# Moving the feed-forward and normalisation order behind layer 0's attention loop, and the query transposes of layer 1's loop

### Which function is being tuned?

```python
# layer 0
h = modulate(layer_norm(x, ln1_w, ln1_b), sh_msa, sc_msa)
x = x + g_msa[:, None, :] * attention(h, wq, wk, wv, wo, wo_b)
h = modulate(layer_norm(x, ln2_w, ln2_b), sh_mlp, sc_mlp)
h = jax.nn.gelu(h @ fc1_w + fc1_b, approximate=False) @ fc2_w + fc2_b
x = x + g_mlp[:, None, :] * h
...
# layer 1
h = _modulate(_ln(x), sh_msa, sc_msa)
qkv = (h @ w_qkv + b_qkv).reshape(B, N, 3, nh, hd).transpose(2, 0, 3, 1, 4)
attn = jax.nn.softmax(jnp.einsum('bhqd,bhkd->bhqk', q, k) * hd ** (-0.5), axis=-1)
...
hmid = jax.nn.gelu(jnp.einsum('tc,ech->eth', xf, w1) + b1[:, None, :], approximate=True)
eo = jnp.einsum('eth,ehc->etc', hmid, w2) + b2[:, None, :]
moe = jnp.einsum('te,etc->tc', cw, eo).reshape(B, N, C)
return x + g_mlp[:, None, :] * moe
```

### What was edited?

Behind layer 0's loop: `down(1)` goes ahead of the second half's up projection; the transposes of layer 1's first normalised half go ahead of `down(2)` and `down(3)`; the main part of the up projection goes ahead of its tails in both halves, the last 64 hidden features by themselves at the end; VectorE normalises that half ahead of the last columns of the modulation; GpSimd's eleven gate products of layer 1 are split 4, 4, 3 around the powers instead of 6, 5; two keep-warm matmuls move from ahead of the first projection to behind it. In layer 1's loop: `transposes_qm1(n)` goes ahead of `exp_scores1(n - 1)`.

```diff
--- before.py
+++ after.py
@@ -59,6 +59,8 @@
 PROJ_BANK = (7, 5, 3)
 UP_BANK = ((0, 1, 2), (4, 7, 2))
 DOWN_BANK = (0, 1, 3, 2)
+
+UP_ORDER = (0, 2, 1, 3)
 KQ1_BANK = (7, 6, 5, 4, 7, 7, 7, 7)
 EX1_BANK, QM1_BANK = 4, 6
 PV1_BANK, TOK1_COL = (7, 7, 0, 1), 2 * P
@@ -423,16 +425,19 @@
             rstd_of(1, 0)
             tails_normalised(1, 0)
             pool.wait_ge(ln[1]["zr"], TU)
-            for i in range(GATED0, GATED0 + 6):
+            for i in range(GATED0, GATED0 + 4):
                 gate_products(i)
             pool.wait_ge(ln[1]["zr"], TU)
             rstd_of(1, 1)
             tails_normalised(1, 1)
             pool.wait_ge(ln[1]["zr"], T)
-            for i in range(GATED0 + 6, GATED):
+            for i in range(GATED0 + 4, GATED0 + 8):
                 gate_products(i)
             rstd_of(2, 0)
             tails_normalised(2, 0)
+            pool.wait_ge(ln[2]["zr"], TU)
+            for i in range(GATED0 + 8, GATED):
+                gate_products(i)
             rstd_of(2, 1)
             tails_normalised(2, 1)
             pool.wait_ge(s["qk_ev"], 2 * T)
@@ -547,7 +552,7 @@
 
                     act.wait_ge(a0["pv"], NGRP - 2)
                 for m in range(0, NM0 - 1, 2):
-                    act.wait_ge(s["fc1_mm"], NM0 * u + (m + 2 if u else 4 + m // 2))
+                    act.wait_ge(s["fc1_mm"], NM0 * u + 3 + m // 2)
                     act.activation(hm0[:, u, m:m + 2, :], ps[:, UP_BANK[u][m // 2], :].rearrange("p (m s) -> p m s", m=2),
                                    ACT.Gelu).then_inc(s["gelu"], 1)
                 act.wait_ge(s["fc1_mm"], NM0 * (u + 1))
@@ -775,21 +780,21 @@
             residual_ffn(0)
             tile_sums(2, 0)
             tile_variance(2, 0)
-            columns(3)
-            modulation(3)
             residual_ffn(1)
             tile_sums(2, 1)
             tile_variance(2, 1)
             variance_eps(2, 0)
+            normalise(2, 0)
+            columns(3)
+            modulation(3)
+            tails(2, 0)
             residual_ffn(2)
             tile_sums(2, 2)
-            normalise(2, 0)
             tile_variance(2, 2)
             residual_ffn(3)
             tile_sums(2, 3)
             tile_variance(2, 3)
             variance_eps(2, 1)
-            tails(2, 0)
             normalise(2, 1)
             tails(2, 1)
 
@@ -1094,25 +1099,21 @@
                 last.then_inc(s["proj_mm"], 1)
 
 
+            def up_main(u, ms):
+                pe.wait_ge(ln[1]["h"], u + 1)
+                for m in ms:
+                    r = P if m < NM0 - 1 else R0
+                    mm(ps[0:r, UP_BANK[u][m // 2], SU * (m % 2):SU * (m % 2 + 1)], w1_m[:, m * P:m * P + r], hT[:, u, :],
+                       start=(m % 2 == 0), stop=False, skip_group_check=True)
+
             def up_tails(u, ms):
 
                 pe.wait_ge(ln[1]["r"], u + 1)
                 for m in ms:
                     r = P if m < NM0 - 1 else R0
                     g = RG * (m // 2)
-                    last = mm(ps[0:r, UP_BANK[u][m // 2], SU * (m % 2):SU * (m % 2 + 1)], w_tail[g:g + KT_, W_FC1 + m * P:W_FC1 + m * P + r],
-                              hR[g:g + KT_, u, :], start=(u == 1 and m % 2 == 0), stop=(u == 0), tile_position=(g, 0), skip_group_check=True)
-                    if u == 0:
-                        last.then_inc(s["fc1_mm"], 1)
-
-            def up_main(u, ms):
-                pe.wait_ge(ln[1]["h"], u + 1)
-                for m in ms:
-                    r = P if m < NM0 - 1 else R0
-                    last = mm(ps[0:r, UP_BANK[u][m // 2], SU * (m % 2):SU * (m % 2 + 1)], w1_m[:, m * P:m * P + r], hT[:, u, :],
-                              start=(u == 0 and m % 2 == 0), stop=(u == 1), skip_group_check=True)
-                    if u == 1:
-                        last.then_inc(s["fc1_mm"], 1)
+                    mm(ps[0:r, UP_BANK[u][m // 2], SU * (m % 2):SU * (m % 2 + 1)], w_tail[g:g + KT_, W_FC1 + m * P:W_FC1 + m * P + r],
+                       hR[g:g + KT_, u, :], start=False, stop=True, tile_position=(g, 0), skip_group_check=True).then_inc(s["fc1_mm"], 1)
 
             def down(t):
                 u = t // TU
@@ -1176,27 +1177,30 @@
             transpose_last_heads0(1)
             up_main(0, range(1, 2))
             project_last_heads0(1)
-            up_main(0, range(2, NM0))
+            up_main(0, range(2, NM0 - 1))
             pe.wait_ge(s["wf_in"], 48)
-            up_tails(0, (0, 2, 4, 1, 3))
+            up_tails(0, UP_ORDER)
+            up_main(0, range(NM0 - 1, NM0))
+            up_tails(0, (NM0 - 1,))
             transpose_main(1, 1)
             transpose_tails(1, 1)
             pe.wait_ge(s["gated"], GATED0)
             pe.wait_ge(s["ones_h"], 1)
             down(0)
-            up_tails(1, (0, 2, 4, 1, 3))
-            up_main(1, range(NM0))
             down(1)
+            up_main(1, range(NM0 - 1))
+            up_tails(1, UP_ORDER)
+            up_main(1, range(NM0 - 1, NM0))
+            up_tails(1, (NM0 - 1,))
+            transpose_main(2, 0)
+            transpose_tails(2, 0)
             down(2)
             down(3)
             pe.wait_ge(s["wq1_in"], 16)
             pe.wait_ge(s["wt1_in"], 16 * TU)
-            transpose_main(2, 0)
-            transpose_tails(2, 0)
-            keep_warm(7, 2)
             project_main(1, 0)
             project_tails(1, 0)
-            keep_warm(7, 2)
+            keep_warm(7, 4)
             transpose_main(2, 1)
             transpose_tails(2, 1)
             keep_warm(7, 3)
@@ -1284,9 +1288,9 @@
             for n in range(NPAIR):
                 if n + 2 < NPAIR:
                     max_scores1(n + 2)
+                transposes_qm1(n)
                 if n:
                     exp_scores1(n - 1)
-                transposes_qm1(n)
                 if n + 4 < NPAIR:
                     transposes_kq1(n + 4)
                 if n in PV1_STEP:
```

### What does the profiler show before the change?

The page is one execution under the profiler, slowest core; times in us unless marked ns, Lnnn a source line. Parts: engine busy times, 40 slices in busy tenths (PEclk is TensorE's granted clock), DMA queues, the critical chain, the costliest instruction groups (busy, mean ns, idle before and its releaser), DMA issues.

```text
span 156.6 us, 4030 instructions; the slowest of 8 cores (150.1 to 156.6 us)
## 1 busy us (share of the span) xinstructions
PE 133.7 (85%) x1167; PEld 74.7 (48%) x1167; DVE 93.8 (60%) x257; ACT 78.8 (50%) x149; POOL 62.8 (40%) x191
## 2 busy tenths in 40 slices
PE   5689986876988898879898799989987898769993
PEld 2255642332333333534445356664444576329882
DVE  0495588767699999894545252074989852242611
ACT  3422425779788788586830401216367974511400
POOL 7282878864453322234018880044078220021100
PEclk9999999999999999999999955699999999999999
DMA  4978201101011111013960002500000000000000
GB/s 87 219 167 279 84 31 38 23 19 29 17 27 29 19 25 31 17 25 90 281 65 32 26 19 75 226 2 4 0 2 0 4 0 4 0 2 4 0 2 19
DMA packets 7429, 7.93 MB, mean 51 GB/s; under 512 B 5364, under 2 KB 6154, under 8 KB 7118
## 3 DMA queue, kind: packets, MB, share of 16 engines
q1 hardware_dynamic: 7408, 7.68, 18.9%
HBM read 6.55 MB, written 0.07 MB: 42 GB/s over the span
## 4 chain that ended last, share of the span: by engine, by line
PE 46%; POOL 12%; issue 12%; DVE 11%; DMA 9%; ACT 4%; SPq 3%; DVEq 0%; POOLq 0%; ACTq 0%
DMA b_row<-in_b 6%; PE ps L1351 3%; PE ps L1051 3%; PE ps L1112 3%; DVE nmx L743 3%; PE ps L1316 3%; SPq L295 3%; PE ps L1029 3%; DMA X<-in_x 3%; PE ps L1261 3%; PE ps L885 3%; ACT arena L536 2%; PE ps L1007 2%; PE ps L910 2%; PE ps L1103 2%
## 5 line engine op out<-in xcount | busy, mean ns | idle before, releaser
L743 DVE TENSOR_REDUCE nmx<-ps 128x2 f32<-128x1024 f32 x32 | 38.3, 1220 | 6.5 <-PE ps L1007 6.2
L536 ACT ACTIVATE arena<-ps 128x512 f32<-128x512 f32 x64 | 34.8, 596 | 8.8 <-PE ps L1029 7.2
L885 PE MATMUL ps<-warm 128*128 128x512 bf16 x69 | 21.0, 408 | 2.2 <-DVE warm L678 1.6
L1051 PE MATMUL ps<-arena,vS 128*32 128x256 f32 x256 | 16.9, 384 | 1.1 <-DVE o_tok L711 0.6
L1029 PE MATMUL ps<-qmT,kqT 64*128 64x256 bf16 x128 | 12.6, 271 | 3.8 <-ACT arena L536 3.8
L365 POOL CAST qk<-nmx 128x2 bf16<-128x2 f32 x32 | 6.1, 192 | 21.2 <-DVE nmx L743 20.8
L314 POOL TENSOR_TENSOR rstd<-ve,minus_half 128x2 f32<-128x2 f32 (+1 forms) x7 | 4.9, 697 | 24.2 <-DVE ve L626 24.2
L1007 PE MATMUL ps<-kqT 64*128 64x512 bf16 x64 | 12.6, 385 | 0.7 <-DVE kqT L703 0.5
L885 PEld LDWEIGHTS ps<-warm 128*128 128x128 bf16 x69 | 6.6, 105 | 9.9 <-issue 7.3
L551 ACT ACTIVATE arena<-ps 128x512 f32<-128x512 f32 x4 | 2.3, 596 | 17.0 <-PE ps L1112 8.7
L1051 PEld LDWEIGHTS ps<-arena,vS 128*32 128x32 f32 x256 | 7.2, 109 | 7.0 <-issue 4.4
(11 more groups left out here) (175 smaller groups left out, 242.5 us busy)
## 6 DMA issues: line engine op xcount, KB each, us to landing
w<-in_w_e SPq DMA_DIRECT2D x1, 1296.0 KB, 8.5
w_m<-in_w SPq DMA_DIRECT2D x1, 1152.0 KB, 6.5
w_m<-in_ada_cols SPq DMA_DIRECT2D x1, 870.0 KB, 9.9
qmT<-qk SPq DMA_TRANSPOSE x32, 2.2
wq_m<-in_wqkv SPq DMA_DIRECT2D x2, 216.0 KB, 8.1
w_tail<-in_w_tails SPq DMA_DIRECT2D x2, 153.3 KB
arena<-in_ada_cols SPq DMA_DIRECT2D x1, 290.0 KB, 5.5
X<-in_x SPq DMA_DIRECT2D x1, 288.0 KB, 4.1
```

The lines of the kernel that those rows point to most:

```text
L536: act.activation(prob0[:, g % NPROB, 2 * (n % 2) + hh, 2 * cp:2 * cp + 2, :].rearrange("p c q -> p (c q)"), ps[:, EX_BANK + v % NEX, :], A ...
L743: v.tensor_reduce(nmx[:, k, :], ps[:, b:b + 2, :], AX.X, ALU.max, negate=True).then_inc(a0["m_max"], 1)
L885: mm(ps[:, bank, :], warm[:, 0:P], warm[:, :], start=True, stop=True)
L1051: last = mm(ps[RG * h:RG * (h + 1), PV_BANK[g], 0:SU], vS[:, hg, c, h, :], prob0[:, g % NPROB, h, c, :], start=(c == 0), stop=(c == T - 1) ...
```

### What were the times without the change?

| what | us |
|---|---|
| time, median of 3 runs | 160.15 |
| lowest and highest of the 3 | 158.35, 167.15 |
| the profiled execution, its own time | 158.18 |
| its span (slowest core, core 7) | 156.6 |
| spans of the 8 cores | 156.5, 150.1, 156.1, 150.2, 156.2, 154.4, 151.3, 156.6 |
| busy on core 7: TensorE, VectorE, ScalarE, GpSimd | 133.7, 93.8, 78.8, 62.8 |

### Faster or slower?

The changed kernel took 152.94 us (median of 4 runs, 151.68 to 156.76), against 159.31 us for the kernel before beside it.

A forecast was written before the change was run, and what follows sets the result against it. TensorE was taken to set the pace behind layer 0's loop; reordering was to save 1.2 to 1.5 us, full clock on all cores about 5 us more at one chance in three; likeliest 157.5 us, range 151.5 to 160.0.

The forecast's parts named there:

- the clock's share in the sum: TensorE, all cores: closing its small idle gaps may keep all eight at full clock, about 5 us more; chance one in three.
- the case given one chance in three: All eight cores keep full TensorE clock because the small idle gaps are closed, giving about 5 us more.
- The norm's wait behind down(1): Core 3, layer 1's first norm: 2.85 us wait hidden, down(2) and down(3) now on the path at 1.23 each, leaving 0.4 us.
- The gate products ahead of the power: Core 7, GpSimd: power waits behind six gate products; with four ahead, 0.8 us of that goes.
- Layer 1's loop: Last pair's query copy hidden, some 0.3 us, while early pairs wait for GpSimd's parts; counted as nothing.
- The sum without the clock: Norm's wait, gate products and layer 1's loop together: about 1.2 to 1.5 us gained.
- The way to a slower time: A half-clock stretch stays and a second, or exps held back by GpSimd, leads to about 162 us; slower by over 2%: 0.08.

### Why was the prediction right in direction and range, and too cautious in size?

The forecast was 157.5 us, within 151.5 to 160.0; the kernel took 152.94 us, against 159.31 us before.

**The main cause.** TensorE's stretch at half clock behind layer 0's loop lasted about 10.2 us on the slowest cores before; it became rarer, and where it was traced in a kernel that keeps the new order it lasted about 3.4 us (the changed kernel's own trace has none). Of the core spans of the kernel before, 27 of 64 had a mean clock of 0.968 or less and 14 more a mean of 0.989; after, 3 of 24 had 0.989 and none less. Spans at 0.968 or less had a median of 156.2 us and those at full clock 150.9 us, so a long stretch costs 5.3 us; after, a core at 0.989 took 151.1 us against 149.6 us with full clock. That 1.5 us rests on three spans; over all eight kernels the difference of these medians is 1.5 to 2.8 us. The time is that of the slowest of eight, and each of the eight executions behind those 64 had at least one long stretch. That the changed kernel is never down for long is not shown: in the run of 156.76 us that the count leaves out one core had 0.967 and 155.2 us, and it has no trace.

**The order behind the fall sets its length: shown.** The clock falls at 87 to 91 us, in the transposes or the first down product. Before, ten products of 17 rows came next and ran at half clock, and the clock was back only around the end of the 128-row products behind them. With those ten put behind the 128-row products, and nothing else changed, no core span of 24 was below 0.97 and the ratio to before was 0.981 (0.970 to 0.991). With the second down product put ahead of them, and nothing else changed, again none of 24 (ratio 0.986, 0.968 to 1.003). Either move is enough to take the stretches of 10 us away; the changed kernel has both. The traces bear this out on every core that fell: in all seven stretches of about 10.2 us behind layer 0's loop (five in the kernel before, two with only the gate products cut) the ten products lie inside, and in all 22 of about 3.4 us (over five kernels, each with one of the two moves or both) they do not. What it is about these ten products is open: their 17 rows, their placing side by side on groups of rows, or the time that they take were not told apart.

**The step that failed** was the clock's share in the sum. The prediction took the stretch to be all or nothing: it stays at its full cost if one core of eight falls, or it vanishes on all, at one chance in three, if TensorE's small pauses are closed. A third case, a stretch that stays and is short, was not in it. The pauses were the wrong handle for the length. With only the gate products cut from six to four a core fell with TensorE busy for 5.86 of the 6 us around it, stayed down for 10 us, and the time was 157.2 us (ratio 0.991, 0.986 to 0.995). With all of the change but that cut the pause was back, cores still fell, and each was back at full clock after about 3.4 us in the profiled execution: 154.0 to 155.7 us. The kernel before shows it too: of the 3 us from 87 us on core 6 stood still for 0.59 us and kept full clock, while core 5 fell at 87.3 us and had stood still for 0.14 of the 3 us up to 87 us.

That the time lies in the range owes something to luck. In one of the three runs counted, the fastest, no core fell, which is the case given one chance in three, but the reason given for it, the closed pauses, was not shown to be what prevents a fall. The changed kernel with layer 1's old order, the same program until behind most falls, had a mean clock under 0.994 on 12 of 32 core spans in place of 3 of 24; it took 153.5 us, although its loop is 0.4 us shorter.

The Trainium skill, page "TensorE: Matmul & The Clock Gate", section "HAM oscillation — how this bites in real kernels", ties the fall to pauses of TensorE in which it waits for data, longer than any in this stretch. The kernel with only the gate products cut fell with pauses of 0.14 us in 6 us, so here a fall came without such a pause, and the measurement decides. Two cores of the kernel with all of the change but that cut, which stood still for 1.01 and 1.15 of 3 us and kept 1.00, agree with that page of the Trainium skill.

**Smaller terms.**
- The norm's wait behind down(1), 2.85 us, is gone, and the two down products that filled it stand on the path at 1.23 us each, as forecast. The 0.4 us forecast for this was too small: from the first down product to the second half's transposes core 3 went from 14.3 to 12.8 us, 1.6 us with unrounded ends. Of it about 1.0 lies behind both the up projection and down(1) (7.12 to 6.15 us): beside the 0.4, the transposes took 0.59 in place of 0.93 us, and the projection 2.13 in place of 2.37 us. The rest, 0.4 in the up projection and 0.2 in the down products, is seen and was not taken apart.
- The gate products ahead of the power: 0.8 us forecast on core 7, and the gap between variance and power went from 0.86 to 0.15 us. With the cut alone the ratio was 0.991, which is 1.5 us, but from two runs, and the number of fallen cores is in it. On core 3 the power had not been held up before, and this term gives nothing there.
- Layer 1's loop was counted as nothing, with a gain of 0.3 us at the end and a loss at the start. It costs 0.4 us: the loop took 27.80 to 27.83 us, and with its old order put back 27.34 to 27.42. The first exps start 0.72 us later because the scores for them now stand behind a transpose that waits for GpSimd; hiding the last copy may give part of it back. The loss is half a microsecond under a gain of six.
- The sum without the clock, 1.2 to 1.5 us, came out at 1.3 us on core 3 (150.2 to 148.9), but by errors that cancel: 1.6 us from the norm in place of 0.4, nothing from the gate products in place of 0.8, and 0.3 us lost in the loop (27.52 to 27.83).
- The way to a slower time, a second stretch at half clock or exps held back pair after pair until 162 us, did not come; of it only these 0.4 us came.

**How often a core falls** is not settled. Over all eight kernels, 87 of 144 core spans had a mean clock under 0.994 with six gate products ahead of the power, and 34 of 96 with four (falls elsewhere in the kernel are in both counts). That speaks for the pause having a part in it, but the kernels were not all run side by side, and kernels that are the same program until behind most falls gave 3 of 24, 12 of 32 and 13 of 24, so a single kernel's count says little. Right ahead of every fall stand the first half's last products of 17 rows and four transposes; no run took those from there, so whether they bring the fall is untested.

### What carries over to other kernels?

When the slowest of several cores sets the time, compare its span with that of a core whose granted clock stayed full, before anything else: here 5.3 us lay between cores with a long stretch at half clock and cores without one (medians), and the change gave a core at full clock 1.3 to 2.5 us. A fall of the clock has a chance and a length, and what shortens it need not be what prevents it; here it was worth ordering the products that follow so that the ten of 17 rows come last. A reordering that starts one operand early may put a wait for a third engine in front of work that was ready, so each swap of a bundle is worth a run with that swap alone put back.

### What did the runs show of the hardware that was not expected?

The granted clock of TensorE went to half on cores that had been busy for 5.86 of 6 us, and stayed at 1.00 on others that had stood still for 1.01 and 1.15 of 3 us (with six gate products in the changed kernel, cores 2 and 7). Behind layer 0's loop only two lengths of the stretch were seen in eight traces, about 10.2 us (seven times) and about 3.4 us (22 times). At half clock the same ten products of 128 rows took 4.83 us, and 2.47 us at full clock. The levels seen in the windows were 1.00 and 0.50 only, with values between them where a window held an edge; the Trainium skill, page "TensorE: Matmul & The Clock Gate", section "What's actually happening", describes these two states, 2.4 and 1.2 GHz, and by that the trace agrees. Two kernels that are the same program up to layer 1's loop had falls on 3 of 24 core spans and on 12 of 32, so a change of half a microsecond in this kernel can be read only from a stretch of the trace, not from the time of the slowest core.
